# Four stacked graph layers on one core: layer 1's attention numbers as two more columns of a product, a key bias as a value column, and new lists for all engines

## The chip, the cores and the metric

The kernel runs on one core of a Trainium2 chip. The metric is the device time of one execution in microseconds (us), as a median of several runs. A core has a matrix engine (PE, with its weight loads shown as PEld), a vector engine (DVE), an activation engine (ACT), a general engine (POOL) and an engine (SP) that here only issues transfers between memory and the core. Each engine works through its own list in order and waits on semaphores for the others.

## The reference

Thirty-two graphs of 256 nodes with 256 features, each with its own 256 x 256 adjacency matrix, go through four layers. Each layer's result is added to its input and normalised per node.

```
# layer 0: attention with the adjacency as a factor
w   = adj * exp((x Wq' + bq)(x Wk' + bk)')          # 256 x 256
out = (w / rowsum(w)) (x Wv' + bv)
# layer 1: additive attention, two hops
sj, si = (x Wv + bv) aw[:d], (x Wv + bv) aw[d:]     # one number per node each
e   = leaky_relu(sj[None, :] + si[:, None] + ab, 0.2)
T   = adj * exp(e) ; T = T / rowsum(T)
out = relu(x Wk0 + T (x Wk1) + T (T x Wk2) + biases)
# layer 2: two hypergraph convolutions with a normalisation between
G   = H B^-1 H'  with H = (adj != 0) ;  D from H and adj's first row
out = D^-1 G norm(relu(D^-1 G x W1' + b1)) W2' + b2 + x
# layer 3: mean aggregation
out = relu([x, adj x / rowsum(adj)] W')
x   = layernorm(x + out)                             # after each layer
```

## The kernel before, in words

Everything of a graph fits the core, so there is no tiling beyond 128 rows: a 256 x 256 matrix is two tiles of 128 x 256. Products are made in a fast 32-bit matmul format. To keep accuracy each operand X is split into a high part X_hi and a low part X_lo, and a product is three matmuls per tile of depth (hi*hi, hi*lo, lo*hi): the helper `product` in line 1019 records most of them. A 256 x 256 product is twelve matmuls. The high part is written by ACT (`high_part`, line 442), the low part by DVE (`low_part`, line 757) or POOL (line 340).

The four layers of different graphs run at the same time, as a pipeline. Each engine has a function `tick(run, k)` that lists its steps by hand; `run(step, lag)` does the step for graph k - lag. `walk` runs the first ticks one by one, then a loop whose body holds four ticks (the buffers of small numbers rotate by four), then the last ticks one by one. So each engine jumps back once in four ticks: PE first between its ticks 6 and 7, DVE and POOL between their ticks 7 and 8, ACT between 8 and 9. There is one buffer for nearly everything, so a step of the next graph waits until the last reader of this one is done.

The steps that matter below, for one graph:

- Layer 0: xT_hi and xT_lo split the loaded transposed input xT. t (PE) multiplies it with Wq Wk', t_hi and t_lo split the result, sT makes the transposed scores, eT (ACT) exponentiates them, pT (POOL) multiplies with the loaded adjacency A0, pT_hi and pT_lo split, v makes the values, pv the weighted sum. z0 and stats0 (DVE), rs0 (POOL), x1 (ACT) add and normalise.
- The key bias adds a number per key to the scores. Before, sT adds it by two extra matmuls per tile with row_rep, a matrix whose columns all hold that weight vector.
- Layer 2's graph matrix is made early: HT and binv (DVE), HTb (ACT, four operations), gram (PE), G_hi, G_lo, dinv, and dT (PE), which transposes two columns of numbers.
- Layer 1: x1T transposes; si (PE) makes a row of numbers repeated over the partitions, sj (DVE) the other numbers by two products with a running sum; zs (ACT) and lk (DVE) make the leaky relu, e1, T, T_hi, T_lo the weights; y2, y1, y0 are the three products with Wk; z1 and z2 the hops, w1 and h1 (DVE) their scaling.
- Layer 2: uT, u, h, r, sqs, y, ss, hstat, yf, u2, z3. Layer 3: x3T, yb, ya, ag, z4, stats4, outp, and the store.

The stations on which PE waits are written into its steps, for example

```
            def gram(g, at, loaded):
                pe.wait_ge(s["HTb"], at())
                pe.wait_ge(s["z0"], at())
```

and SP reloads each input buffer when its last reader has finished, in the order that its list gives:

```
            def load_xT(m):
                sp.wait_ge(s["xT_lo"], m)
                load("xT", xT, ld_xT, m)
            def load_A0(m):
                sp.wait_ge(s["pT"], m)
                sp.wait_ge(s["HTw"], m)
                load("adjT", A0, ld_A0, m)
```

A1 waits for T of the graph before, A3 for its aT_lo, x for its z0, and the store for outp.

Of the kernel before, what the change touches and what calls it, by code (L numbers as in the profile page):

```python
# [5 lines left out]
F32 = mybir.dt.float32  # L6
# [8 lines left out]
G = 4  # L15
# [38 lines left out]
def build_graph_stack(nc, A):  # L54
# [10 lines left out]
    with ctx:  # L65
# [19 lines left out]
        sj_bc = sb("sj_bc", [P, D])  # L85
# [38 lines left out]
        sm = [sb(f"sm{g}", [P, 138]) for g in range(G)]  # L124
# [36 lines left out]
        def sjraw(g):  # L161
            return sm[g][:, 114:116]

# [33 lines left out]
        def tl(t):  # L197
# [5 lines left out]
        names = """xT_hi xT_lo xb t_ps t_hi t_lo sT_ps v_ps eT v_hi v_lo pT pT_hi pT_lo pv_ps inv0 z0  # L203
            st0 mv0 ve0 rs0 nb0 x1
            HT bsafe brec b_hi b_h b_lo HTw HTb G_ps G_hi G_lo dsafe drec dinv dT_ps wbc
            x1T_ps x1T_hi x1T_lo sjr sjc y2_ps y2_hi y2_lo si_ps zs lk e1 T T_hi T_lo y1_ps y0_ps y1 y0
# [9 lines left out]
        ld_qk, ld_score, ld_value, ld_layer1, ld_layer2, ld_layer3 = (  # L216
            sem("ld_qk"), sem("ld_score"), sem("ld_value"), sem("ld_layer1"), sem("ld_layer2"), sem("ld_layer3"))
# [26 lines left out]
        awj_col, awi_col = cols[:, 4:6], cols[:, 6:8]  # L244
        abv_col = cols[:, 8:10]
# [7 lines left out]
        def _(sp):  # L253
# [75 lines left out]
        def _(pool):  # L329
# [22 lines left out]
            def xb(g, at, loaded):  # L352
                pool.wait_ge(ld_x, loaded())
                pool.wait_ge(ld_value, 16 * 2)
                pool.tensor_tensor(x[:, :, :], x[:, :, :], bv_bc[:, None, :].to_broadcast([P, NT, D]), ALU.add)\
                    .then_inc(s["xb"], 1)
# [61 lines left out]
            def tick(run, k):  # L418
                run(xT_lo, 0)
                run(rs1, 2)  # L420
                run(xb, 0)
                run(rs2, 3)
                run(x2_lo, 2)
                run(yf_lo, 3)
                run(T, 1)
                run(T_lo, 1)
                run(pT, 0)
                run(u_lo, 2)
                run(pT_lo, 0)
# [10 lines left out]
        def _(act):  # L440
# [10 lines left out]
            def layer1_high():  # L451
                act.wait_ge(ld_layer1, 16 * 9)
                for k in range(K):
                    last = act.activation(wk_hi[:, :, k, :], st_kw[k], ACT.Copy)
# [10 lines left out]
            def xT_hi(g, at, loaded):  # L465
                act.wait_ge(ld_xT, loaded())
                freed(act, s["sT_ps"], at(1))
                freed(act, s["v_ps"], at(1))
# [44 lines left out]

            def y2_hi(g, at, loaded):
                act.wait_ge(s["y2_ps"], at())
                high_part(Y1[:, 0, :, 0:D], bank(1, 1), "y2_hi")

            def zs(g, at, loaded):
                act.wait_ge(s["si_ps"], at())
                act.wait_ge(s["sjc"], at())  # L520
                for t in range(NT):
                    last = act.activation(E1[:, t, :], bank(1, 0)[:, 0], ACT.Relu, bias=sj_col(g)[:, t:t + 1])  # L522
                last.then_inc(s["zs"], 1)
# [77 lines left out]
            def tick(run, k):  # L601
                run(xT_hi, 0)
                run(yb_hi, 4)
                run(G_hi_step, 1)
                run(ya_sb, 4)
# [3 lines left out]
                run(outp, 5)  # L609
                run(wbc, 1)  # L610
                run(x1T_hi, 1)
                run(x2, 2)
                run(x2_hi, 2)
                run(zs, 1)
                if k == 0:
                    act.wait_ge(p_done, 2)
# [680 lines left out]
```

## Time and profile before

| | |
|---|---|
| median of 3 runs | 1088.69 us (1088.07 to 1091.24) |
| the profiled execution: its time | 1089.51 us |
| its span, first to last instruction | 1087.7 us |
| mean granted clock of PE | 0.969 |
| busy: PE, DVE, ACT, POOL | 999.1, 812.8, 697.2, 667.1 us |
| matmuls | 7996 |

The span is what the trace covers; the time of the execution is 1.8 us longer. A granted clock of 1.00 is PE's full 2.4 GHz. A matmul's duration in the trace reaches from its start to the modelled end of its drain, so consecutive matmuls overlap; how fast they follow each other is read from their starts. In the timeline a row with "xN" joins N instructions, and its duration is from the first start to the last end.

### The profile page before, as it was taken

What the parts mean: (1) busy time and instruction counts of PE and PEld (TensorE: products, weight loads), DVE (VectorE), ACT (ScalarE), POOL (GpSimd) and SP (SyncE); (2) the same over time, 40 slices, a digit from 0 to 9 for tenths busy, and PEclk for the clock granted to TensorE, in tenths of its full rate; (3) what the DMA queues carried; (4) which work ended last, traced back from release to release, by engine and by line L of the source; (5) the groups of instructions that cost most, each with busy time, mean ns of one, the idle gap of its engine ahead of it and who ended that gap; (6) DMA issues with size and microseconds to landing.
All of it is one profiled execution on the core that took longest, in us unless ns stands there. A gap on an engine that the chain in (4) does not pass through costs nothing.

```text
span 1087.7 us, 22953 instructions
## 1 busy us (share of the span) xinstructions
PE 999.1 (92%) x7996; PEld 978.6 (90%) x7996; DVE 812.8 (75%) x3096; ACT 697.2 (64%) x1382; POOL 667.1 (61%) x713
## 2 busy tenths in 40 slices
PE   7788999899998999989999999989999899999974
PEld 6778999899998999989999999989999899999863
DVE  5667888777886788867888678868788768888743
ACT  3466667676665767656776566666667477676641
POOL 2357666666665666656767566657676566766541
PEclk9899999999998999999999899999999899999986
DMA  7011111111111111201112101112111111110000
GB/s 218 30 40 40 50 40 59 60 41 59 31 59 50 59 60 39 59 32 49 59 59 59 41 31 59 56 54 59 42 57 39 47 54 59 59 49 30 21 30 19
DMA packets 59098, 56.04 MB, mean 52 GB/s; under 512 B 6368, under 2 KB 58592, under 8 KB 58976
## 3 DMA queue, kind: packets, MB, share of 16 engines
q1 hardware_dynamic: 58976, 54.42, 16.3%
q8 instruction: 76, 1.25, 0.5%
q14 instruction: 46, 0.38, 0.1%
HBM read 46.02 MB, written 8.39 MB: 50 GB/s over the span
## 4 chain that ended last, share of the span: by engine, by line
PE 62%; DVE 25%; issue 7%; ACT 4%; POOL 1%; DVEq 0%; DMA 0%; ACTq 0%; SPq 0%; POOLq 0%
PE ps L1019 53%; PE ps L1083 4%; DVE sm L742 3%; DVE ps L881 2%; DVE RA L757 2%; DVE Z L886 2%; DVE Z L777 2%; PE ps L1123 1%; ACT E L522 1%; DVE K L858 1%; DVE S2s L912 1%; PE ps L1080 1%; ACT R L560 1%; PE ps L1032 1%; DVE ps L909 1%
## 5 line engine op out<-in xcount | busy, mean ns | idle before, releaser
L1019 PE MATMUL ps<-wk_hi,RA 128*128 128x256 f32 x768 | 162.2, 294 | 6.2 <-DVE K L858 6.2
L1019 PE MATMUL ps<-Y,RB 128*128 128x258 f32 x1152 | 156.1, 284 | 2.2 <-ACT R L537 0.7
L1019 PEld LDWEIGHTS ps<-Y,RB 128*128 128x128 f32 x1152 | 143.7, 189 | 3.1 <-issue 1.9
L1019 PEld LDWEIGHTS ps<-wk_hi,RA 128*128 128x128 f32 x768 | 131.1, 199 | 11.6 <-DVE K L858 11.6
L344 POOL TENSOR_TENSOR sm<-sm,minus_half 128x2 f32<-128x2 f32 x128 | 92.1, 720 | 79.6 <-DVE sm L753 79.6
L447 ACT ACTIVATE X<-Z,sm 128x256 f32<-128x256 f32 x192 | 104.3, 592 | 22.1 <-POOL sm L346 21.8
L1019 PE MATMUL ps<-wk_lo,RA 128*128 128x256 f32 x384 | 111.4, 290 | 0.0
L340 POOL TENSOR_TENSOR RL<-R,RH 128x1024 fp32r<-128x1024 f32 x32 | 77.2, 2413 | 52.9 <-ACT RH L442 52.9
L340 POOL TENSOR_TENSOR RB<-E,RB 128x512 fp32r<-128x512 f32 x64 | 82.8, 1294 | 39.1 <-ACT RB L442 39.1
L1019 PE MATMUL ps<-w_hi,RA 128*128 128x256 f32 x512 | 100.4, 288 | 4.0 <-DVE RA L757 4.0
L742 DVE BATCH_NORM_STATS2 sm<-Z 128x6 f32<-128x256 f32 x256 | 95.4, 415 | 1.2
L340 POOL TENSOR_TENSOR RY<-YF,RY 128x512 fp32r<-128x512 f32 x32 | 41.4, 1293 | 87.7 <-ACT RY L442 87.7
L1019 PE MATMUL ps<-w_hi,RH 128*128 128x258 f32 x256 | 74.8, 292 | 19.0 <-DVE S2s L912 19.0
L1019 PE MATMUL ps<-RB,w_hi 128*128 128x256 f32 x512 | 89.7, 278 | 1.1 <-POOL RB L340 1.1
L1019 PEld LDWEIGHTS ps<-w_hi,RA 128*128 128x128 f32 x512 | 84.3, 196 | 4.8 <-DVE RA L757 4.8
L757 DVE TENSOR_TENSOR Y<-ps,Y 128x512 fp32r<-128x512 f32 x96 | 65.7, 685 | 19.9 <-ACT Y L442 19.9
L522 ACT ACTIVATE E<-ps,sm 128x256 f32<-128x256 f32 x64 | 26.9, 471 | 82.4 <-PE ps L1019 82.4
L1019 PEld LDWEIGHTS ps<-RB,w_hi 128*128 128x128 f32 x512 | 77.4, 188 | 1.4 <-POOL RB L340 1.3
L442 ACT ACTIVATE Y<-ps 128x512 fp32r<-128x512 f32 x96 | 57.8, 602 | 30.6 <-PE ps L1019 29.8
L1019 PEld LDWEIGHTS ps<-wk_lo,RA 128*128 128x128 f32 x384 | 76.3, 199 | 0.0
L1019 PE MATMUL ps<-w_lo,RA 128*128 128x256 f32 x256 | 73.8, 288 | 0.0
L361 POOL TENSOR_TENSOR E<-E,A 128x512 f32<-128x512 f32 x32 | 41.4, 1292 | 51.5 <-ACT E L479 51.4
(180 smaller groups left out, 3182.6 us busy)
## 6 DMA issues: line engine op xcount, KB each, us to landing
A<-in_adjT SPq DMA_DIRECT2D x96, 256.0 KB, 2.8
xT<-in_xT SPq DMA_DIRECT2D x32, 256.0 KB, 2.7
x<-in_x SPq DMA_DIRECT2D x32, 256.0 KB, 3.1
out_x<-O SPq DMA_DIRECT2D x32, 256.0 KB, 3.3
st_w<-in_W2T SPq DMA_DIRECT2D x1, 512.0 KB, 6.1
st_w<-in_W1T SPq DMA_DIRECT2D x1, 512.0 KB, 6.6
st_w<-in_W3T SPq DMA_DIRECT2D x1, 512.0 KB, 7.0
st_bk<-in_bk SPq DMA_DIRECT2D x1, 384.0 KB, 6.3
```

The source lines that it names most:

```text
L340: pool.tensor_tensor(lo, full, hi.bitcast(F32), ALU.subtract).then_inc(s[done], 1)
L344: pool.tensor_tensor(rstd(l, g), veps(l, g), minus_half[:, :], ALU.pow).then_inc(s["rs" + l], 1)
L361: pool.tensor_tensor(E0[:, :, :], E0[:, :, :], A0[:, :, :], ALU.mult).then_inc(s["pT"], 1)
L442: act.activation(hi, full, ACT.Copy).then_inc(s[done], 1)
L447: last = act.activation(dst[:, t, :], src[:, t, :], ACT.Identity, bias=nbias(l, g)[:, t:t + 1], scale=rstd(l, g)[:, t:t + 1])
L522: last = act.activation(E1[:, t, :], bank(1, 0)[:, 0], ACT.Relu, bias=sj_col(g)[:, t:t + 1])
L742: last = dve.bn_stats(stats(l, g, t), src[:, t, :])
L757: dve.tensor_tensor(lo, full, hi.bitcast(F32), ALU.subtract).then_inc(s[done], 1)
L777: last = dve.scalar_tensor_tensor(Z0[:, t, :], ps[0][:, t, 0:D], rinv(0, g)[:, t:t + 1], x[:, t, :], ALU.mult, ALU.add)
L881: last = dve.scalar_tensor_tensor(bank(1, 0)[:, t], bank(1, 0)[:, t], rinv(1, g)[:, t:t + 1], R1[:, 2 + t, :], ALU.mult, ALU.add)
L1019: last = pe.matmul(out, lhs(k, a), rhs(k, b), start=(k == 0 and m == 0), stop=(k == kt - 1 and m == 2))
L1083: last = pe.matmul(bank(0, 1)[:, j], RA0[:, a, k, tl(j)], RB0[:, b, k], start=False, stop=(k == DT - 1 and m == 2))
```

## The change

- Layer 1's si and sj: both are products of x1 with a fixed vector. The two vectors become columns 257 and 258 of the third weight matrix Wk2, so y2's product makes both numbers for each node. scol (DVE) takes them out of the result and adds the constants; siT (PE) turns si into a row, by two transposes of a broadcast column. si and sj as steps go. zs reads siT's result and comes ahead of y2_hi; lk becomes two operations; y0 now waits for y2_lo instead of lk.
- Layer 0's key bias: its weight vector becomes a 257th column of the value weights, and a 258th column is zero. v is made first, ahead of t. ccol (ACT) takes the column, and eT adds it as a bias per partition, in two operations instead of one. row_rep and its four matmuls per graph go. sT's operands change sides.
- All engines' lists are written anew, SP's too. HTb moves from lag 0 to lag 1, y2 from lag 1 to lag 0 (the last step of PE's tick), A1's reload from lag 2 to lag 1, z4 from lag 4 to lag 3, u and x2b from lag 2 to lag 1, rs1 from lag 2 to lag 1.
- The preparation: the loads of the first tick are reordered (xT first, Wq after the value weights), the folds for row_rep, si and sj are replaced by smaller ones.

```diff
-        v_hi, v_lo = sb("v_hi", [P, DT, D], F32R), sb("v_lo", [P, DT, D], F32R)
-        wk_hi, wk_lo = sb("wk_hi", [P, DT, K, D], F32R), sb("wk_lo", [P, DT, K, D], F32R)
+        v_hi, v_lo = sb("v_hi", [P, DT, DY], F32R), sb("v_lo", [P, DT, DY], F32R)
+        wk_hi, wk_lo = sb("wk_hi", [P, DT, K, DY], F32R), sb("wk_lo", [P, DT, K, DY], F32R)
...
-            weights(ld_qk, (st_wq, tiles(A["Wq"])), (st_wk, tiles(A["Wkey"])))
             load("xT", xT, ld_xT, 0)
-            weights(ld_score, (bq_col, column(A["bq"], DT)), (bk_col, column(A["bkey"], DT)))
-            weights(ld_value, (st_vT, tiles(A["WvT"])), (bv_bc[:, :], A["bv"].partition_broadcast(P)))
+            weights(ld_score, (st_wk, tiles(A["Wkey"])), (bq_col, column(A["bq"], DT)), (bk_col, column(A["bkey"], DT)))
+            weights(ld_value, (st_vT, tiles(A["WvT"])))
+            weights(ld_qk, (st_wq, tiles(A["Wq"])))
+            weights(ld_bv, (bv_bc[:, :], A["bv"].partition_broadcast(P)))
...
             for k in range(B + 6):
+                reload(k, load_A0, 0)
+                reload(k, load_A1, 1)
+                reload(k, load_A3, 3)
+                turn(k, store, 6)
                 reload(k, load_xT, 0)
-                reload(k, load_A1, 2)
-                reload(k, load_A0, 0)
-                reload(k, load_A3, 3)
                 reload(k, load_x, 0)
-                turn(k, store, 6)
...
             def eT(g, at, loaded):
                 act.wait_ge(s["sT_ps"], at())
-                act.activation(E0[:, :, :], bank(0, 1), ACT.Exp, bias=bqbk[:, 0:1]).then_inc(s["eT"], 1)
+                act.wait_ge(s["ccol"], at())
+                for j in range(NT):
+                    last = act.activation(E0[:, j, :], bank(0, 1)[:, j], ACT.Exp, bias=c_col(g)[:, j:j + 1])
+                last.then_inc(s["eT"], 1)
...
             def v_hi_step(g, at, loaded):
                 act.wait_ge(s["v_ps"], at())
-                high_part(Y0[:, 0, :, 0:D], bank(0, 0), "v_hi")
+                act.activation(c_col(g), ps[0][:, :, D], ACT.Identity, bias=bqbk[:, 0:1]).then_inc(s["ccol"], 1)
+                high_part(Y0[:, 0, :, 0:D], ps[0][:, :, 0:D], "v_hi")
...
-            def sj(g, at, loaded):
...
+            def scol(g, at, loaded):
+                dve.wait_ge(s["y2_ps"], at())
+                dve.tensor_copy(si_col(g), ps[1][:, :, D + 1])
+                dve.tensor_scalar(sj_col(g), ps[1][:, :, D], e_const[:, 0:1], None, ALU.add)
+                dve.tensor_scalar(sj_fifth(g), ps[1][:, :, D], e_const[:, 0:1], 0.2, ALU.add, ALU.mult)\
+                    .then_inc(s["sjc"], 1)
...
             def sT(g, at, loaded):
                 pe.wait_ge(s["t_lo"], at())
                 for j in range(NT):
-                    for k in range(DT):
-                        pe.matmul(bank(0, 1)[:, j], row_rep[:, k, :], RA0[:, 0, k], start=(k == 0), stop=False)
...
+                    last = product(bank(0, 1)[:, j], lambda k, a: RB0[:, a, k, tl(j)], lambda k, b: RA0[:, b, k], DT)
...
             def pv(g, at, loaded):
                 pe.wait_ge(s["pT_lo"], at())
-                pe.wait_ge(s["v_lo"], at())
...
+            def t(g, at, loaded):
+                pe.wait_ge(s["v_lo"], at())
...
+            def siT(g, at, loaded):
+                pe.wait_ge(s["sjc"], at())
+                for j in range(NT):
+                    last = pe.transpose(ps[1][:, j, DY:DY + P], si_col(g)[:, j:j + 1].to_broadcast([P, P]), ident[:, :])
+                last.then_inc(s["siT_ps"], 1)
```

The lists after, with the lag of each step in brackets (the steps of the first ticks' preparation left out):

```
SP    A0(0) A1(1) A3(3) store(6) xT(0) x(0)
PE    v(0) uT(2) siT(1) u2(3) t(0) h(2) y0(1) sT(0) y1(1) x3T(3) z1(1) yb(3) pv(0) ya(3) z2(1)
      gram(0) y(2) x1T(0) ss(2) ag(3) dT(0) y2(0)
ACT   xT_hi(0) yb_hi(4) HTb(1) ya_sb(4) outp(5) G_hi(1) x1(1) x1T_hi(1) x2(2) wbc(1) x2_hi(2) yf_hi(3)
      v_hi(0) zs(1) u_hi(2) y2_hi(1) e1(1) t_hi(0) aT_hi(3) T_hi(1) x3(3) r(2) eT(0) y1_sb(1) x3T_hi(3)
      pT_hi(0) sq(2) r_hi(2) w1_hi(1)
DVE   v_lo(0) lk(1) z3(3) stats3(3) y2_lo(1) HT(0) t_lo(0) y0_sb(1) stats4(4) binv(0) x3T_lo(3) w1(1)
      sqs(2) z0(0) yb_lo(3) stats0(0) h1(1) stats1(1) G_lo(0) dinv(0) x1T_lo(0) hstat(2) x2b(1) yf(2)
      scol(0) z4(3) u(1)
POOL  xT_lo(0) rs2(3) x2_lo(2) yf_lo(3) xb(0) u_lo(2) T(1) rs3(3) T_lo(1) aT_lo(3) pT(0) pT_lo(0)
      rs4(4) w1_lo(1) r_lo(2) rs0(0) rs1(1)
```

Before, they were:

```
SP    xT(0) A1(2) A0(0) A3(3) x(0) store(6)
PE    t(0) si(1) y2(1) y0(1) uT(2) sT(0) u2(3) y1(1) v(0) z1(1) h(2) pv(0) x3T(3) z2(1) gram(0) yb(3)
      ya(3) y(2) dT(0) x1T(0) ss(2) ag(3)
ACT   xT_hi(0) yb_hi(4) G_hi(1) ya_sb(4) x1(1) outp(5) wbc(1) x1T_hi(1) x2(2) x2_hi(2) zs(1) t_hi(0)
      yf_hi(3) e1(1) y2_hi(1) T_hi(1) u_hi(2) eT(0) y1_sb(1) pT_hi(0) v_hi(0) HTb(0) aT_hi(3) w1_hi(1)
      x3(3) r(2) x3T_hi(3) r_hi(2) sq(2)
DVE   t_lo(0) z4(4) y2_lo(1) HT(0) u(2) x2b(2) binv(0) y0_sb(1) z3(3) stats3(3) v_lo(0) w1(1) stats4(4)
      z0(0) x3T_lo(3) stats0(0) h1(1) sqs(2) dinv(0) yb_lo(3) G_lo(0) stats1(1) sj(0) x1T_lo(0) hstat(2)
      yf(2) lk(0)
POOL  xT_lo(0) rs1(2) xb(0) rs2(3) x2_lo(2) yf_lo(3) T(1) T_lo(1) pT(0) u_lo(2) pT_lo(0) rs3(3)
      w1_lo(1) aT_lo(3) r_lo(2) rs4(4) rs0(0)
```

## Rows read from the trace of the kernel before

**Rows 1.** The page's first part: busy time, share of span, instructions.
```profile
PE 999.1 (92%) x7996; PEld 978.6 (90%) x7996; DVE 812.8 (75%) x3096; ACT 697.2 (64%) x1382; POOL 667.1 (61%) x713
```

**Rows 2.** Timeline of PE, one tick: start, duration, instruction, idle before and releaser.
```profile
563.08 0.38 PE L1117 MATMUL ps<-ident,sm 128*128 128x128 f32 x2
...
569.58 0.39 PE L1019 MATMUL ps<-wk_hi,RA 128*128 128x256 f32 x1 [0.22 <-DVE K L858]
...
571.13 1.58 PE L1019 MATMUL ps<-GB,RB 128*128 128x256 f32 x12
572.55 0.40 PE L1080 MATMUL ps<-RA,row_rep 128*128 128x256 f32 x2
...
577.27 0.28 PE L1019 MATMUL ps<-v_hi,RA 128*128 128x256 f32 x1
...
590.53 0.36 PE L1019 MATMUL ps<-w_hi,RH 128*128 128x258 f32 x1 [0.44 <-DVE S2s L912]
...
593.48 0.38 PE L1117 MATMUL ps<-ident,sm 128*128 128x128 f32 x2
```

**Rows 3.** Timelines of PE and DVE: an early gap, and around two jumps.
```profile
85.76 0.36 PE L1019 MATMUL ps<-w_hi,RH 128*128 128x258 f32 x1 [3.08 <-DVE S2s L912]
...
209.09 0.38 PE L1117 MATMUL ps<-ident,sm 128*128 128x128 f32 x2
...
213.83 0.48 PE L1019 MATMUL ps<-RA,qk_hi 128*128 128x256 f32 x1 [2.05 <-issue]
...
244.78 0.38 PE L1117 MATMUL ps<-ident,sm 128*128 128x128 f32 x2
...
253.59 0.88 DVE L762 SCALAR_TENSOR_TENSOR RB<-ps,qk_col,RB 128x256 fp32r<-128x256 f32 x2 [2.36 <-issue]
...
276.29 0.38 PE L1117 MATMUL ps<-ident,sm 128*128 128x128 f32 x2
```

**Rows 4.** Busy time by stretch: stretch, length, engines, PEclk, DMA share, GB/s.
```profile
84.00:90.00 6.00, 4.24 (x36) 4.27 (x37) 5.01 (x24) 1.92 (x4) 3.78 (x6) 1.00 0.26 87
214.00:221.00 7.00, 6.59 (x31) 6.29 (x32) 1.32 (x3) 2.24 (x6) 0.19 (x2) 0.52 0.03 6
```

**Rows 5.** Timeline of DVE, the tick of rows 2.
```profile
568.84 0.69 DVE L858 SCALAR_TENSOR_TENSOR K<-E,ps 128x512 f32<-128x512 f32 x1 [1.06 <-ACT E L522]
569.57 0.88 DVE L762 SCALAR_TENSOR_TENSOR RB<-ps,qk_col,RB 128x256 fp32r<-128x256 f32 x2
```

**Rows 6.** Timeline of ACT, the tick of rows 2.
```profile
567.96 0.84 ACT L522 ACTIVATE E<-ps,sm 128x256 f32<-128x256 f32 x2 [1.79 <-PE ps L1019]
...
577.47 0.60 ACT L537 ACTIVATE R<-ps 128x512 f32<-128x512 f32 x1 [2.00 <-PE ps L1019]
...
579.38 0.50 ACT L497 ACTIVATE HTb<-HT,sm 128x256 fp32r<-128x256 f32 x1
...
580.98 0.62 ACT L442 ACTIVATE RB<-A 128x512 fp32r<-128x512 f32 x1
```

**Rows 7.** Timeline of POOL, the tick of rows 2.
```profile
575.54 1.29 POOL L361 TENSOR_TENSOR E<-E,A 128x512 f32<-128x512 f32 x1 [0.82 <-ACT E L479]
```

**Rows 8.** Timeline of SP: issue, duration of the issue, transfer.
```profile
584.89 0.37 SPq L261 DMA_DIRECT2D A<-in_adjT  x1
...
586.00 0.47 SPq L309 DMA_DIRECT2D out_x<-O  x1
...
592.07 0.37 SPq L261 DMA_DIRECT2D xT<-in_xT  x1
592.48 0.47 SPq L261 DMA_DIRECT2D A<-in_adjT  x1
```

**Rows 9.** DMA issues of rows 8: size, us from issue to landing.
```profile
out_x<-O SPq DMA_DIRECT2D x1, 256.0 KB, 3.7
...
xT<-in_xT SPq DMA_DIRECT2D x1, 256.0 KB, 2.7
A<-in_adjT SPq DMA_DIRECT2D x1, 256.0 KB, 3.0
```

More of the change, by code:

```diff
@@ L202, in build_graph_stack @@
         stored = sem("stored")
-        names = """xT_hi xT_lo xb t_ps t_hi t_lo sT_ps v_ps eT v_hi v_lo pT pT_hi pT_lo pv_ps inv0 z0
+        names = """xT_hi xT_lo xb v_ps ccol v_hi v_lo t_ps t_hi t_lo sT_ps eT pT pT_hi pT_lo pv_ps inv0 z0
             st0 mv0 ve0 rs0 nb0 x1
             HT bsafe brec b_hi b_h b_lo HTw HTb G_ps G_hi G_lo dsafe drec dinv dT_ps wbc
-            x1T_ps x1T_hi x1T_lo sjr sjc y2_ps y2_hi y2_lo si_ps zs lk e1 T T_hi T_lo y1_ps y0_ps y1 y0
+            x1T_ps x1T_hi x1T_lo y2_ps sjc siT_ps zs lk y2_hi y2_lo e1 T T_hi T_lo y1_ps y0_ps y1 y0
             z1_ps den1 inv1 w1 w1_hi w1_lo z2_ps h1 z1n st1 mv1 ve1 rs1 nb1 x2
@@ L419, in tick @@
                 run(xT_lo, 0)
-                run(rs1, 2)
-                run(xb, 0)
                 run(rs2, 3)
@@ L453, in layer1_high @@
                 for k in range(K):
-                    last = act.activation(wk_hi[:, :, k, :], st_kw[k], ACT.Copy)
+                    last = act.activation(wk_hi[:, :, k, 0:D], st_kw[k], ACT.Copy)
                 last.then_inc(p_hi, 1)
@@ L512, in x1T_hi, with zs @@
                 high_part(RA1[:, 0], bank(1, 0), "x1T_hi")
-            def y2_hi(g, at, loaded):
[L515 to L523, printed above, removed]
+            def zs(g, at, loaded):
+                act.wait_ge(s["siT_ps"], at())
+                for t in range(NT):
+                    last = act.activation(E1[:, t, :].rearrange("p (b n) -> p b n", b=2), ps[1][:, :, DY:DY + P],
+                                          ACT.Relu, bias=sj_col(g)[:, t:t + 1])
+                last.then_inc(s["zs"], 1)
+            def y2_hi(g, at, loaded):
+                act.wait_ge(s["lk"], at())
+                high_part(Y1[:, 0, :, 0:D], ps[1][:, :, 0:D], "y2_hi")
             def e1(g, at, loaded):
@@ L603, in tick @@
                 run(yb_hi, 4)
+                run(HTb_step, 1)
+                run(ya_sb, 4)
+                run(outp, 5)
                 run(G_hi_step, 1)
-                run(ya_sb, 4)
                 run(x1, 1)
@@ L661, in split @@
                 return dve.tensor_tensor(lo, full, hi.bitcast(F32), ALU.subtract)
-            dve.wait_ge(ld_score, 16 * 2)
+            for half in (v_hi, v_lo):
+                dve.memset(half[:, :, D + 1:DY].bitcast(F32), 0.0)
+            dve.wait_ge(ld_score, 16 * 3)
             dve.wait_ge(p_const, 1)
@@ L1066, in _, with v @@
             pe.wait_ge(p_const, 3)
-            def t(g, at, loaded):
+            def v(g, at, loaded):
                 pe.wait_ge(s["xT_lo"], at())
                 freed(pe, s["wbc"], at(1))
+                vw = (v_hi, v_lo)
+                for j in range(NT):
+                    last = product(ps[0][:, j, 0:DY], lambda k, a: RA0[:, a, k, tl(j)], lambda k, b: vw[b][:, k, :], DT)
+                last.then_inc(s["v_ps"], 1)
+            def t(g, at, loaded):
+                pe.wait_ge(s["v_lo"], at())
                 qk = (qk_hi, qk_lo)
@@ L1078, in sT @@
                 for j in range(NT):
-                    for k in range(DT):
-                        pe.matmul(bank(0, 1)[:, j], row_rep[:, k, :], RA0[:, 0, k], start=(k == 0), stop=False)
-                    for k in range(DT):
-                        for m, (a, b) in enumerate(((0, 0), (0, 1), (1, 0))):
-                            last = pe.matmul(bank(0, 1)[:, j], RA0[:, a, k, tl(j)], RB0[:, b, k],
-                                             start=False, stop=(k == DT - 1 and m == 2))
-                last.then_inc(s["sT_ps"], 1)
-            def v(g, at, loaded):
-                pe.wait_ge(s["t_lo"], at())
-                vw = (v_hi, v_lo)
-                for j in range(NT):
-                    last = product(bank(0, 0)[:, j], lambda k, a: RA0[:, a, k, tl(j)], lambda k, b: vw[b][:, k, :], DT)
-                last.then_inc(s["v_ps"], 1)
+                    last = product(bank(0, 1)[:, j], lambda k, a: RB0[:, a, k, tl(j)], lambda k, b: RA0[:, b, k], DT)
+                last.then_inc(s["sT_ps"], 1)
             def weighted(layer, weights, values):
@@ L1252, in tick @@
                 run(h, 2)
+                run(y0, 1)
+                run(sT, 0)
+                if k == 0:
+                    fold_layer1()
+                run(y1, 1)
+                run(x3T, 3)
+                run(z1, 1)
+                if k == 3:
+                    pe.wait_ge(p_done, 7)
+                run(yb, 3)
                 run(pv, 0)
```

231 lines of the change are left out of this document (97 added, 134 removed).

## The prediction

> **What bounds the kernel now.** First the busy shares: PE works 92% of the span [rows 1], and every other engine less. So a step's price is what it puts on PE, or what it makes PE wait. Next PE's timeline. The transposes dT come once per graph, so the distance between two of them is one tick: 563.08 to 593.48 is 30.4 us. In it PE stops twice: y0 waits for lk (0.22 us idle), y for sqs (0.44) [rows 2]. A stop costs more than its idle time, since the array drains and refills: y0's twelve matmuls take 1.55 us from 569.58, the next twelve 1.42 [rows 2]. With about 0.25 for that at each, the stops cost 1.15 and PE's own work is 29.25. A matmul of 256 columns is 0.118 (1.42/12).
>
> Then the ticks that differ. Each engine's loop jumps back every fourth tick. Where PE jumps, dT to dT is 35.7 (209.09 to 244.78); where DVE jumps, one tick on, it is 31.5 (to 276.29) [rows 3]. PE stands 2.05 behind its jump [rows 3], and for 7 us more runs at clock 0.52, between its levels of 1.2 and 2.4 GHz, 31 matmuls in 6.59 us [rows 4]. DVE stands 2.36 behind its own [rows 3]. That is six ticks of each kind, 16 plain ones, three for filling, a head and a tail.
>
> **The change, part by part.** *PE's work.* sT loses its four row_rep matmuls, si its six: 10 x 0.118 = 1.18 less a tick. siT adds two transposes; dT's two take 0.38 with the drain [rows 3], so about 0.22. Two more columns in 24 matmuls are under 1% of them, which I leave out. PE's work becomes 28.3.
>
> *Other engines' work.* DVE loses sj's two 256-column products and their small followers, gains scol's three two-column operations, and has lk cut in two: 0.69 becomes about 0.88, as another operation of two pieces [rows 5]. It stays below PE. ACT gains ccol, about 0.2, and eT becomes two pieces: 0.84, as zs's two [rows 6]. ccol hides under PE's uT and u2; eT's growth stands in the loop below.
>
> *The order: waits on PE.* From v's start I add steps along the new list: 1.43 per product of twelve, 0.2 from PE's last column to an engine that waits (577.27 to 577.47 at y1_sb [rows 2, 6]), 0.15 from an engine back to PE. t waits for v_lo, which DVE reaches after u: 4.5, just when PE is there. h waits for siT, then zs (0.84), u_hi (about 0.6, as y1_sb) [rows 6] and u_lo (1.29, as pT [rows 7]): 0.2 late. z1 waits for y1_sb (0.60), with only x3T's 0.44 between y1 and z1 where v's 1.42 stood: 0.55 late. scol waits for y2, the tick's last product, with z4, u and v_lo, hence t, queued behind it on DVE; by my list DVE gets there 0.3 after y2, so this costs 0 to 0.3, and I take 0. The old stops at y0 and y go: by the list y2_lo and sqs are ready a good half microsecond early or more; if not, they cost at most today's 1.15. PE alone would then reach gram at 21.4 (sT ends at 11.85; y1, x3T, the 0.55 and five products follow) and close the tick at 29.2.
>
> *The order: SP's queue.* Here I part from that sum. SP now issues A0, A1, A3, store, xT. A0's reload waits for pT of the graph in work, and the four behind it wait with it, though their own conditions are long met. So five transfers of 256 KB leave in one burst after pT, xT last. ACT's xT_hi waits for xT, and behind it in ACT's list stand yb_hi and HTb, for which gram waits, and ya_sb, outp, G_hi, x1. Before, xT went out first in SP's tick (592.07, with A1 0.41 behind it [rows 8]) and had most of a tick to land.
>
> When does the fifth land? The trace has no burst of five. xT alone takes 2.7; A1, behind it, lands 3.0 after its own issue, so 3.4 after xT's; in a burst of three, from 584.89, the store lands at 586.00 + 3.7, 4.8 after the first issue [rows 8, 9]. Extrapolated, 0.7 for each further transfer gives 5.5, and 1.05 gives 6.9. If transfers did not hold each other up at all, four issues of 0.41 and 2.7 would give 4.35. I take 5.7, near the lower extrapolation, because the burst of three was issued with 0.3 of slack inside and contains a write.
>
> The loop is then: v to sT on PE 11.85; 0.2, eT 0.84, pT 1.29 and hand-overs, so pT ends at 14.3; the burst 5.7, 20.0; xT_hi and yb_hi 0.52 each (consecutive ACT operations overlap a little), HTb 1.60 from 579.38 to 580.98 and its end 0.1 [rows 6], hand-overs 0.2: 22.95. gram starts there, 1.55 behind PE, and gram, y, x1T, ss, ag, dT, y2 take 7.8: **30.75** a tick, 0.35 more than now. With 4.35 for the burst it would be 29.4, with 6.9 it would be 31.95.
>
> The Trainium skill has a rule that speaks against the change (DMA: Bandwidth & Descriptors, Queues, rings and completion order): transfers issued from one engine use the same rings in order, and a completion is signalled only after every earlier write of its DMA engine. By that rule xT waits out all four; the landings above, 2.7, 3.4, 4.8, agree. The same page's fit (Anatomy of one DMA), a fixed 2.0 us and bytes at 436 GB/s, would land the fifth at an estimated 5.0; by it the tick would be 30.05 and the time about 1090.
>
> *The jumps.* DVE's jump falls between u and v_lo, and t waits for v_lo with nothing to spare: 2.3 late instead of the 1.1 of today (31.5 against 30.4), 6 x 1.15 = +6.9. PE's costs what it does today, but today it swallows y0's stop: 6 x 0.4 = +2.4. ACT's jump lies before xT_hi, where ACT waits anyway.
>
> *Head and tail.* In the first tick v, v_hi and v_lo come ahead of t: 12 matmuls at 0.21 (6.59/31, the slow clock [rows 4]), 0.6 and 0.69 for ACT and DVE, hand-overs 0.6: +4.4. row_rep's fold goes, but mm_qk waits for Wq, now sixth on SP; I take +4 (between 2 and 6). The three filling ticks are short of y, ag and two transfers of the burst: -1.3. The tail has y2 and scol ahead of siT but shorter waits later: +0.5, give or take 2.
>
> *Sum.* 28 ticks x 0.35 = +9.8; no store yet in two of them, -1.4; +6.9; +2.4; +4; -1.3; +0.5: +20.9. The profiled execution took 1089.5, its span 1087.7 and 1.8 around it; it lies 0.8 above the median of 1088.7. From the median: 1109.6, say **1109**.
>
> **The rivals.** *The burst hides.* ACT comes to xT_hi after w1_hi, which follows z1 (done at 15.65), w1 on DVE (about 1.3, two small operations and a pair of 0.88 [rows 5]) and takes 0.6 itself: about 17.7. From there to gram is 2.95, so gram has 0.75 to spare, and if xT lands within 4.1 of pT it never waits: the tick is 29.2, 28 x -1.2 = -33.6, with the other terms -21, 1068. For it: xT's own 2.7. Against it: the growing landings [rows 9]. The plain tick is shorter than today's below a landing of 5.3, the whole below 5.0.
>
> *The clock falls.* My tick has a gap of 1.5 at gram, and one of 2.3 at t where DVE jumps. PE's jump costs 35.7 - 30.4 = 5.3, of which 2 is the gap, so a fall costs up to 3.3. Six of them make 20: 1129. For it: behind PE's jumps the clock falls [rows 4]. Against it: a gap of 3.08 at 85.76 [rows 3] left it at 1.00 in the six us around it [rows 4]. The Trainium skill's page TensorE: Matmul & The Clock Gate (HAM oscillation) warns of recurring idle gaps after which the clock drops; the trace bears it out for the jumps, not for the single gap.
>
> *It cancels.* With a burst of 5.0 the tick's gain of 0.35 is eaten by jumps and head: within 3 us of now.
>
> **How the numbers follow.** xT's loop gates the tick: 0.57, nearly all of it slower. The burst hides, or nearly: 0.26, faster. The clock falls besides: 0.10, slower. It cancels: 0.07. A change of 0.3% (3.3 us) is about what a measurement of this kernel can tell. That makes faster 0.27, same 0.08, slower 0.65. The burst's upper end, 6.9, would give 1143; I cut the range at 1132, as I hold that end for unlikely, and start it at 1066, the hidden burst with a little to spare. The forecast's own range is 1092 to 1132.
>
> **What would show it.** In the profile after: ACT idle before xT_hi, ended by xT's DMA, 31 times, near 2 us each; PE idle before gram, released by HTb; xT's landing well above 2.7. z1 should show a short wait on y1_sb, and t one of over 2 us where DVE jumps. sT should be 12 matmuls, siT two transposes. If ACT's idle before xT_hi is missing, the burst hid and the step on SP's queue is wrong. If gram waits for something else, or PE stops elsewhere by more than half a microsecond, my list sum is. A dT distance of 29.2 decides for the first rival, 30.75 for me.

## The result and the profile after

The changed kernel takes **1151.46 us** (median of 4 runs, 1150.5 to 1161.57) against 1088.38 for the kernel before on the same chip (1087.22 to 1091.24): a ratio of 1.060, 95% interval 1.055 to 1.065. The forecast was 1109, with 1132 as its upper end. The profiled execution took 1150.5, its span is 1148.5, 60.8 more than before.

The page of the kernel after: busy times and, from its part 4, the chain that ended last.

```profile
PE 995.2 (87%) x7736; PEld 966.5 (84%) x7736; DVE 778.4 (68%) x2966; ACT 706.3 (61%) x1446; POOL 674.5 (59%) x713
...
PE 59%; DMA 13%; ACT 9%; issue 6%; POOL 5%; SPq 5%; DVE 3%; ACTq 0%; DVEq 0%; POOLq 0%
PE ps L1014 52%; DMA xT<-in_xT 12%; PE ps L1021 4%; POOL E L362 4%; SPq L261 3%; ACT E L481 2%; ACT HTb L501 2%; ACT HTb L502 2%; PE ps L1108 1%; ACT Y L443 1%; SPq L310 1%; PE ps L1027 1%; PE ps L1183 1%; PE ps L1102 1%; ACT RA L443 1%
```

PE makes 260 matmuls less than before [rows 1] and is yet busy for nearly as long, in part because a matmul at a lower clock lasts longer: the mean granted clock is 0.952 over 1148.5 us, against 0.969 over 1087.7, so an estimated 55 us of full clock are missing (1148.5 x 0.048), where it was 34 before. The load of xT, one transfer of 256 KB a graph, is 12% of the chain. The waits of the kernel after (engine, line and tile that waited, for whom: total, times, longest):

```profile
ACT RA L443 <- DMA xT<-in_xT: 96.7, 32, 4.3
...
PE ps L1021 <- ACT HTb L502: 62.9, 30, 3.3
```

Both are waits that the forecast named: ACT in front of xT_hi, and gram on PE for HTb, which stands behind xT_hi on ACT. One tick shows the loop. PE's timeline after, from one gram to the next (ss, on L1183, marks the tick from here on):

```profile
322.67 1.22 PE L1021 MATMUL ps<-HTb,HT 128*128 128x258 f32 x8 [2.06 <-ACT HTb L502]
327.03 0.50 PE L1183 MATMUL ps<-ones,S2s 128*128 128x1 f32 x4
...
344.78 1.71 PE L1014 MATMUL ps<-Y,RB 128*128 128x258 f32 x12 [0.30 <-issue]
354.11 1.22 PE L1021 MATMUL ps<-HTb,HT 128*128 128x258 f32 x8 [1.93 <-ACT HTb L502]
359.98 0.50 PE L1183 MATMUL ps<-ones,S2s 128*128 128x1 f32 x4
```

POOL, SP and ACT in the same tick, from their timelines: pT, the burst, xT_hi and HTb.

```profile
343.58 1.27 POOL L362 TENSOR_TENSOR E<-E,A 128x512 f32<-128x512 f32 x1 [1.73 <-ACT E L481]
```
```profile
344.88 1.39 SPq L261 DMA_DIRECT2D A<-in_adjT  x3
346.32 0.47 SPq L310 DMA_DIRECT2D out_x<-O  x1
346.83 0.47 SPq L261 DMA_DIRECT2D xT<-in_xT  x1
```
```profile
351.35 0.63 ACT L443 ACTIVATE RA<-xT 128x512 fp32r<-128x512 f32 x1 [2.89 <-DMA xT<-in_xT]
...
353.56 0.50 ACT L502 ACTIVATE HTb<-HT,sm 128x256 fp32r<-128x256 f32 x1
```

From gram at 322.67 pT ends after 22.18 us (344.85); xT_hi can start 6.50 later (351.35); HTb releases gram another 2.76 later (354.11). That makes 31.44. The forecast had 22.1, 5.7 and 2.95, together 30.75.

Gram at 322.67 starts behind an idle time of 2.06, the one at 354.11 behind 1.93. The next two lines are stretches of the kernel after that start at these two grams (columns as in [rows 4]):

```profile
322.60:328.60 6.00, 5.93 (x50) 5.93 (x51) 5.08 (x23) 4.42 (x10) 3.00 (x5) 1.00 0.01 3
354.00:361.00 7.00, 6.89 (x45) 6.89 (x46) 4.57 (x22) 3.91 (x9) 3.01 (x5) 0.76 0.01 2
```

Behind the first the clock is 1.00, behind the second its mean is 0.76, a part of the stretch at 1.2 GHz and the rest at 2.4, and the tick that ends at 359.98 is 32.95 long. Of the 16 plain ticks eight are like this (32.84 to 33.54), and eight take 30.79 to 31.58; their mean is 32.24. Where DVE jumps, PE stands twice, at t and at gram:

```profile
269.34 0.50 PE L1014 MATMUL ps<-RA,qk_hi 128*128 128x256 f32 x2 [2.18 <-DVE Y L757]
...
289.66 1.31 PE L1021 MATMUL ps<-HTb,HT 128*128 128x258 f32 x8 [1.90 <-ACT HTb L502]
295.53 0.50 PE L1183 MATMUL ps<-ones,S2s 128*128 128x1 f32 x4
```

These six ticks take 33.78 to 37.61, 35.91 in the mean; the six in which PE jumps take 35.22. The same columns for two whole ticks, the plain one up to 359.98 and one in which DVE jumps:

```profile
327.03:359.98 32.95, 30.73 (x242) 30.13 (x241) 24.06 (x93) 21.84 (x45) 22.54 (x24) 0.95 0.15 49
395.63:433.24 37.61, 32.06 (x242) 31.44 (x241) 24.04 (x93) 21.95 (x45) 22.42 (x24) 0.91 0.14 43
```

What the clock took from a tick can be estimated as its length times what the granted clock lacks of 1.00: some 1.7 us in the first, 3.4 in the second. Added up over the ticks, that is 13.7 us in the sixteen plain ones, 13.7 in the six in which DVE jumps and 6.8 in the six in which PE jumps. Before, it was 17.1 in those of PE's jump and nothing in the others.

In the 31st tick no further xT is loaded, and there gram does not wait:

```profile
1039.26 0.50 PE L1183 MATMUL ps<-ones,S2s 128*128 128x1 f32 x4
1064.17 1.12 PE L1021 MATMUL ps<-HTb,HT 128*128 128x258 f32 x8
1068.43 0.51 PE L1183 MATMUL ps<-ones,S2s 128*128 128x1 f32 x4
```

It takes 29.17, the 29.2 that the forecast gave PE's list alone.

### The profile page after: what moved, and what is told of

The parts are those of the page before. It is cut to its first block, busy times and chain, and to the rows that moved or that the text cites. A ratio compares the mean times of both kernels' runs of the same rounds, so it can differ in the third digit from the quotient of the medians.

```text
span 1148.5 us, 22323 instructions
## 1 busy us (share of the span) xinstructions
PE 995.2 (87%) x7736; PEld 966.5 (84%) x7736; DVE 778.4 (68%) x2966; ACT 706.3 (61%) x1446; POOL 674.5 (59%) x713
## 4 chain that ended last, share of the span: by engine, by line
PE 59%; DMA 13%; ACT 9%; issue 6%; POOL 5%; SPq 5%; DVE 3%; ACTq 0%; DVEq 0%; POOLq 0%
PE ps L1014 52%; DMA xT<-in_xT 12%; PE ps L1021 4%; POOL E L362 4%; SPq L261 3%; ACT E L481 2%; ACT HTb L501 2%; ACT HTb L502 2%; PE ps L1108 1%; ACT Y L443 1%; SPq L310 1%; PE ps L1027 1%; PE ps L1183 1%; PE ps L1102 1%; ACT RA L443 1%
## 5 line engine op out<-in xcount | busy, mean ns | idle before, releaser
L1014 PE MATMUL ps<-Y,RB 128*128 128x258 f32 x1152 | 161.8, 290 | 15.6 <-issue 11.1
L1014 PE MATMUL ps<-wk_hi,RA 128*128 128x256 f32 (+1 forms) x768 | 157.7, 288 | 1.8 <-DVE RA L757 1.3
L1014 PE MATMUL ps<-wk_lo,RA 128*128 128x256 f32 (+1 forms) x384 | 108.8, 283 | 0.0
L1014 PE MATMUL ps<-RA,RB 128*128 128x256 f32 x768 | 102.5, 283 | 4.8 <-POOL RA L341 2.9
L1014 PEld LDWEIGHTS ps<-RA,RB 128*128 128x128 f32 x768 | 96.0, 190 | 5.8 <-POOL RA L341 3.6
L1014 PE MATMUL ps<-RB,w_hi 128*128 128x256 f32 x512 | 97.1, 292 | 2.4 <-POOL RB L341 1.3
L742 DVE BATCH_NORM_STATS2 sm<-Z 128x6 f32<-128x256 f32 x256 | 95.7, 416 | 2.3
L1021 PE MATMUL ps<-HTb,HT 128*128 128x258 f32 x256 | 41.7, 308 | 62.9 <-ACT HTb L502 62.9
L1021 PEld LDWEIGHTS ps<-HTb,HT 128*128 128x128 f32 x256 | 34.5, 200 | 69.0 <-ACT HTb L502 69.0
L757 DVE TENSOR_TENSOR RA<-ps,RA 128x512 fp32r<-128x512 f32 x64 | 44.2, 691 | 64.5 <-ACT RA L443 64.5
L1014 PE MATMUL ps<-w_lo,RH 128*128 128x258 f32 x256 | 80.3, 314 | 0.0
```

Of the source, the lines that this page charges most:

```text
L742: last = dve.bn_stats(stats(l, g, t), src[:, t, :])
L757: dve.tensor_tensor(lo, full, hi.bitcast(F32), ALU.subtract).then_inc(s[done], 1)
L1014: last = pe.matmul(out, lhs(k, a), rhs(k, b), start=(k == 0 and m == 0), stop=(k == kt - 1 and m == 2))
L1021: last = pe.matmul(out, lhs(k), rhs(k, b), start=(k == 0 and b == 0), stop=(k == kt - 1 and b == 1))
```

## The experiments

My theory after this reading: xT, last of a burst of five, gates gram through ACT's list; the rest of the loss is DVE's jump in front of v_lo, and a clock that falls behind the gaps. The rivals: that the new lists themselves or the longer products are slow, and that a late xT costs by itself, not through what stands behind it.

**1. xT first on SP, as before.**

```diff
             for k in range(B + 6):
+                reload(k, load_xT, 0)
                 reload(k, load_A0, 0)
...
                 turn(k, store, 6)
-                reload(k, load_xT, 0)
```

> The changed kernel with one edit: on SP, xT is issued first in each tick, as before the change, and not behind A0, A1, A3 and the store. Theory 1 (gram waits for HTb, HTb stands behind xT_hi on ACT, and xT_hi waits for a transfer that leaves last in a burst of five after pT): ACT's wait for xT goes, gram starts on time, the plain tick falls from 31.4 to 29.2 us and, with the gap at gram gone, the clock no longer falls after it; by the terms of the prediction about 1067 us. Theory 2 (the new lists have other waits as tight, and the one at gram only hides them): another wait takes its place, the plain tick stays over 30.4, and the time stays over 1088 us.

Measured: 1069.79, ratio to before 0.984 (0.978 to 0.990). The plain tick is 29.2, and neither ACT's wait for xT nor gram's for HTb is left.

**2. HTb ahead of xT_hi on ACT, SP's list as in the change.**

```diff
-                run(xT_hi, 0)
                 run(yb_hi, 4)
                 run(HTb_step, 1)
+                run(xT_hi, 0)
```

> The changed kernel with one edit: on ACT, yb_hi and HTb come ahead of xT_hi; SP's order stays, so xT still leaves last in the burst. Theory 1: xT lands as late as now (some 6.5 us after pT), ACT waits for it less, but gram doesn't, so the plain tick is about 29.2 and the time 1067 to 1075 us. Theory 3 (the burst itself costs, by contention or by loads that come late elsewhere): the time stays over 1110 us.

Measured: 1063.0, ratio 0.981 (0.976 to 0.986); plain tick 29.2. xT still lands 4.5 after its issue, and ACT still waits for it, in this kernel's waits:

```profile
ACT RA L443 <- DMA xT<-in_xT: 32.7, 29, 2.5
```

So a late xT by itself costs nothing. What costs is HTb behind it.

**3. xT second on SP, right behind A0.**

```diff
                 reload(k, load_A0, 0)
+                reload(k, load_xT, 0)
                 reload(k, load_A1, 1)
...
                 turn(k, store, 6)
-                reload(k, load_xT, 0)
```

> The changed kernel with one edit: on SP, xT is issued second, right behind A0, and A1, A3 and the store follow it. A0 still waits for pT, so the five still leave together. Theory 1 (the place in the burst is what costs): xT lands about 3.4 us after the burst's first issue, 3 us earlier than now and before ACT comes to it, so the plain tick is 29.2 and the time within 5 us of the kernel with xT first. Theory 3 (the burst as a whole costs): the time stays over 1110 us.

Measured: 1063.01, ratio 0.980 (0.975 to 0.985). The burst is the same and is still issued behind pT; only xT's place in it is another. SP and ACT in one tick of this run:

```profile
449.24 0.37 SPq L261 DMA_DIRECT2D A<-in_adjT  x1
449.66 0.47 SPq L261 DMA_DIRECT2D xT<-in_xT  x1
```
```profile
452.73 0.62 ACT L443 ACTIVATE RA<-xT 128x512 fp32r<-128x512 f32 x1
```

xT_hi starts 3.49 after the burst's first issue and waits for nothing. The tick is 29.19 (431.46 to 460.65 in PE's timeline).

**4 and 5. xT third, and xT fourth** (one run each), to read how the landing grows with the place. The reload is moved behind A1's, and behind A3's.

> The changed kernel with one edit: on SP, xT is issued third (A0, A1, xT, A3, store). One look, for where xT lands and what that does to the tick. Theory 1: from its second place (3.4 us after the burst's first issue) to its fifth (6.5) each place costs about 1.0, so third is 4.4; gram can bear about 4.1 to 4.4, so the plain tick is 29.2 to 29.5. Theory 3 (the length of the burst, not the place, sets the landing): 6.5 as now and a tick of 31.4.

> The changed kernel with one edit: on SP, xT is issued fourth (A0, A1, A3, xT, store). Theory 1: it lands about 5.4 us after the burst's first issue, gram is about 1.1 late, the plain tick is 30.3. Theory 3: 6.5 and 31.4 as now.

Measured: 1093.86 and 1130.86. Both miss the expectation. With xT third the plain ticks are 29.5 to 30.9 (30.3 in the mean, 29.2 to 29.5 were expected), with xT fourth 31.5 in the mean (30.3 expected). SP and ACT with xT third, then with xT fourth:

```profile
460.45 0.88 SPq L261 DMA_DIRECT2D A<-in_adjT  x2
461.38 0.47 SPq L261 DMA_DIRECT2D xT<-in_xT  x1
```
```profile
466.42 0.63 ACT L443 ACTIVATE RA<-xT 128x512 fp32r<-128x512 f32 x1 [2.39 <-DMA xT<-in_xT]
```
```profile
445.19 1.40 SPq L261 DMA_DIRECT2D A<-in_adjT  x3
446.63 0.47 SPq L261 DMA_DIRECT2D xT<-in_xT  x1
```
```profile
451.34 0.63 ACT L443 ACTIVATE RA<-xT 128x512 fp32r<-128x512 f32 x1 [2.58 <-DMA xT<-in_xT]
```

From the burst's first issue to xT_hi it is 3.49 in the tick shown of the second place, where ACT does not wait, 5.97 in that of the third and 6.15 in that of the fourth, against 6.47 in the fifth. One tick says little, so the table has each transfer's landing after the burst's first issue, as a median over the 26 full bursts of five in each kernel:

| | 1st | 2nd | 3rd | 4th | 5th |
|---|---|---|---|---|---|
| xT second | 2.68 | **3.45** (xT) | 5.68 | 6.37 | 7.11 |
| xT third | 2.68 | 3.40 | **5.47** (xT) | 6.15 | 6.99 |
| xT fourth | 2.69 | 3.44 | 5.54 | **6.24** (xT) | 6.94 |
| the change | 2.77 | 3.49 | 5.16 | 5.89 | **6.67** (xT) |

In the tick of the change shown above, the times from each issue to its landing are, in the order of issue:

```profile
A<-in_adjT SPq DMA_DIRECT2D x1, 256.0 KB, 2.9
A<-in_adjT SPq DMA_DIRECT2D x1, 256.0 KB, 3.2
A<-in_adjT SPq DMA_DIRECT2D x1, 256.0 KB, 4.1
out_x<-O SPq DMA_DIRECT2D x1, 256.0 KB, 4.3
xT<-in_xT SPq DMA_DIRECT2D x1, 256.0 KB, 4.5
```

So a landing goes by the place in the burst and not by which transfer has it. Each place costs some 0.7 us, but from the second to the third it is 1.7 to 2.2. Gram's total wait for HTb is 0, 27.5, 54.4 and 62.9 us.

**6. SP's new list alone, in the kernel before.**

```diff
-                reload(k, load_xT, 0)
-                reload(k, load_A1, 2)
                 reload(k, load_A0, 0)
+                reload(k, load_A1, 1)
                 reload(k, load_A3, 3)
-                reload(k, load_x, 0)
                 turn(k, store, 6)
+                reload(k, load_xT, 0)
+                reload(k, load_x, 0)
```

> The kernel before the change with the SP list of the change (A0, A1 with lag 1, A3, store, xT, x) and nothing else. Theory 1: xT leaves last after pT here too and lands 6.5 us after pT's end, but ACT comes to xT_hi 10.5 us after pT's end (576.83 to 587.40 in the trace of before), so nothing waits: the time is that of before, 1088 us within 4. Theory 3 (this order of loads is bad by itself): 20 us or more slower than before.

Measured: 1086.52, ratio 1.002 (0.999 to 1.004). The time is the expected one, but ACT does wait, which was not expected: in this run's waits it stands for xT nearly as often as in the change, and much more than in the kernel before (once, 3.6):

```profile
ACT RA L442 <- DMA xT<-in_xT: 76.3, 31, 4.0
```

(A1's lag has to move with the order, as in the change. With A1 left at lag 2 behind A0 the engines would wait for each other: A0's load waits for a pT, on POOL a T stands ahead of that pT, and that T waits for that A1.)

There HTb comes seven steps before the end of ACT's list, which xT_hi opens, and has a whole tick's room. It takes both halves of the change to lose this time: a late xT without HTb close behind it costs nothing (runs 2 and 6), and HTb in its new place without a late xT costs nothing either (runs 1 and 3).

**7. DVE's jump moved, in the change.** The loop's body begins seven steps later, so that the jump lies between t_lo and y0_sb instead of between u and v_lo; no step changes its place in DVE's sequence.

```diff
             def tick(run, k):
-                run(v_lo_step, 0)
-                run(lk, 1)
-                run(z3, 3)
-                run(stats3, 3)
-                run(y2_lo, 1)
-                run(HT_step, 0)
-                run(t_lo, 0)
...
-                run(y0_sb, 1)
+                run(y0_sb, 2)
...
+                run(u, 2)
+                run(v_lo_step, 0)
...
+                run(t_lo, 0)
-            walk(dve, B, tick, 5, load_lags=(0,))
+            walk(dve, B, tick, 6, load_lags=(0,))
```

> The changed kernel with DVE's list turned: the loop's body begins at y0_sb and ends with t_lo, so that DVE's jump lies between t_lo and y0_sb and no longer between u and v_lo; the sequence of DVE's operations is the same. SP's order stays that of the change. Theory 4 (DVE's jump holds t up by 2.1 us, and of that gap comes a fall of PE's clock): the six ticks of 34 to 38 us come down to the plain tick's 31.4 to 33, 2.1 to 4 us each, 15 to 25 us in all, so 1127 to 1137 us. Rival (those ticks are long because of gram alone): no change, 1151 us.

Measured: 1131.43, ratio 1.042 (1.037 to 1.047), 20 less than the change.

**8 to 10. Edits together, and no loops at all.** Run 8 is run 3 with run 7's edit, run 9 adds run 2's edit, run 10 is run 3 with every tick of every engine written out in place of the loop of four.

> The two edits together: xT's reload second on SP, right behind A0's, and DVE's loop begun seven steps later, so that its jump lies between t_lo and y0_sb. If the transfer's place and DVE's jump are separate causes, as I hold, their gains add up: xT second alone gave 1063, and its six ticks with DVE's jump were 32.9 us against 29.2, so six times 3.7 = 22 us are to be had, 1041 (1036 to 1048). The rival: the jump, wherever it lies, makes the engine late, and some wait behind it takes the place of the one at t: then no more than 5 us, 1058 or above.

> The run above, and HTb and yb_hi ahead of xT_hi in ACT's list as well. With xT second, ACT no longer waits for it in a plain tick, so by my theory the second protection adds nothing: within 4 us of the run above. The rival, that the early HTb is worth something of its own (G_hi and x1 behind it come sooner), would show 5 us or more less.

> xT second on SP, and every engine's loop written out in full, so that no engine jumps at all (the program is some five times as long). If the six long ticks of PE (31.0 against 29.2) and the six of DVE (32.9 against 29.2) are the price of the jumps, they fall away: 1063 - 6 x 1.8 - 6 x 3.7 = 1030 (1024 to 1037). The rival: the instructions of a long straight program have to be fetched as well, and each engine stands for them elsewhere: then idle time with no releaser is spread over the ticks, and the time is 1055 or above.

Measured: 1040.07, ratio 0.957 (0.952 to 0.961); 1038.99, ratio 0.956 (0.952 to 0.961); and 1027.3, ratio **0.947** (0.942 to 0.953), the fastest version here. In run 8 the only ticks that differ are PE's, from its timeline:

```profile
452.69 0.50 PE L1182 MATMUL ps<-ones,S2s 128*128 128x1 f32 x4
458.52 0.36 PE L1013 MATMUL ps<-v_hi,RA 128*128 128x258 f32 x1 [2.09 <-issue]
...
485.74 0.50 PE L1182 MATMUL ps<-ones,S2s 128*128 128x1 f32 x4
```

They take 31.1 to 33.1; all others take 29.1 to 29.3 until the pipeline empties. Without loops all 29 ticks from the third on take 29.1 to 29.9. The gains add up as separate causes should: 88 us for xT's place, 23 for DVE's jump, 13 for the jumps that are left, of which only PE's show in run 8's ticks. The Trainium skill (Runtime: NRT & Kernel Launch, Instruction fetch mechanics) says that a taken branch breaks the sequential prefetch and that straight code streams with little cost. The runs agree as far as they go: idle times of 1.5 to 2.1 us "<-issue" behind PE's jumps in runs 3 and 8, and none in their place without them. That the idle time is the fetching itself no trace here shows.

**11. Ten matmuls put back into run 3,** as idle work whose results are overwritten.

```diff
                 for j in range(NT):
+                    for again in range(2):
+                        pe.matmul(bank(0, 1)[:, j], RB0[:, 0, 0, tl(j)], RA0[:, 0, 0], start=True, stop=True)
...
                 for j in range(NT):
+                    for again in range(3):
+                        pe.matmul(ps[1][:, j, 0:DY], RA1[:, 0, 0, tl(j)], wk[0][:, 0, K - 1, :], start=True, stop=True)
```

> xT second on SP, with ten matmuls of 256 columns a tick that PE did before and the change takes away put back as idle work: four in front of sT's products and six in front of y2's, whose results are overwritten, so that the output stays the same. If the shorter tick is PE's own work, as the prediction's sum has it (10 x 0.118 = 1.18 us), the plain tick goes from 29.2 to 30.4 and the time from 1063 to 1099 (1094 to 1102). The rival: the gain comes from the two old stops at y0 and y that the new order takes away, not from the matmuls; then the extra work runs partly in slack and the time stays below 1085.

Measured: 1101.2, ratio 1.016 (1.008 to 1.023). The shortest plain ticks are 30.4, as 957.82 to 988.20:

```profile
957.82 0.50 PE L1187 MATMUL ps<-ones,S2s 128*128 128x1 f32 x4
976.69 1.70 PE L1014 MATMUL ps<-Y,RB 128*128 128x258 f32 x12 [0.30 <-issue]
988.20 0.50 PE L1187 MATMUL ps<-ones,S2s 128*128 128x1 f32 x4
```

So the 38 us between the two runs are the removed matmuls (10 x 0.118 x 32 = 37.8). The new lists without them are some 13 slower than the old (1101 against 1088), even with xT in a good place.

**12. The gap at gram filled, in the change.**

```diff
             def gram(g, at, loaded):
-                pe.wait_ge(s["HTb"], at())
                 pe.wait_ge(s["z0"], at())
+                for again in range(12):
+                    pe.matmul(ps[0][:, 0, 0:D], wk[0][:, 0, 0, 0:P], wk[0][:, 0, 0, 0:D], start=True, stop=True)
+                pe.wait_ge(s["HTb"], at())
```

> The kernel after with one addition: while PE waits for HTb before gram, it makes twelve idle matmuls of 256 columns (12 x 0.118 = 1.4 us) into the output bank of gram, which gram then overwrites; the output stays the same. This separates the two things that I hold to have made the change dearer than forecast, the late landing of xT and the fall of PE's clock behind the gap. If the clock falls because PE stands for about 2 us at gram in each tick, then with a gap of some 0.5 us left it falls in few of the ticks: the ticks keep the length that xT's loop gives, 31.3 to 31.6, the eight plain ones of about 33.2 lose 1.7 each and the six with DVE's jump up to 2 each, so the time goes from 1151 to between 1125 and 1140, by more work. The rival: the fall has another cause (the jumps, or the wait at t), and the idle matmuls change nothing or come on top: 1148 to 1165.

Measured: 1136.31, ratio to before 1.045 (1.041 to 1.050), 15 less than the change by 384 matmuls more. PE's timeline, then a stretch from the gram at 323.14 on:

```profile
320.97 1.58 PE L1093 MATMUL ps<-wk_hi 128*128 128x256 f32 x12
323.14 1.22 PE L1021 MATMUL ps<-HTb,HT 128*128 128x258 f32 x8 [0.59 <-ACT HTb L502]
327.51 0.50 PE L1185 MATMUL ps<-ones,S2s 128*128 128x1 f32 x4
```
```profile
323.14:329.14 6.00, 6.00 (x50) 6.00 (x51) 5.03 (x23) 4.42 (x9) 3.02 (x5) 1.00 0.01 3
```

The loop's length is nearly as before: from A0's issue to xT_hi it is 6.55 in this tick (313.83 to 320.38), though SP issued xT later in the burst. But no plain tick is over 32.01 any more, the clock is 1.00 in all sixteen, and their mean is 31.53 instead of 32.24. The granted clock of the whole run rises from 0.952 to 0.971.

## Why the prediction was right in kind and wrong in size

**The order of SP's queue** was the step that decided, and it was right: ACT waits before xT_hi 32 times, gram waits for HTb, and the tick falls to PE's 29.2 when xT goes earlier (runs 1 and 3) or HTb does not wait behind it (run 2). The first rival, that the burst hides, is false here; its condition was a landing within 4.1 of pT, and 6.5 was measured. *The mis-sized term is the landing.* I took 5.7, near the lower extrapolation of 5.5; 6.5 is nearer the upper one of 6.9. Runs 3 to 5 show that neither extrapolation describes it: the 0.7 a transfer holds for every place but the third, which lies 1.7 to 2.2 behind the second. The burst of three had a sign of it (2.7, 3.4, 4.8). Over the 28 ticks the loop's 0.69 too little (31.44 against 30.75) makes 19 us.

The Trainium skill's rule (DMA: Bandwidth & Descriptors, Queues, rings and completion order), that a completion is signalled only after every earlier write of its DMA engine, agrees with the order: in all these bursts the five land in the order of their issue. Why the third is so late no run here shows. The estimate of 5.0, from the same page of the Trainium skill (Anatomy of one DMA), was too low by 1.5; the Trainium skill gives that fit for a transfer that the general engine issues, and here SP issues five.

**The clock** was the larger miss, and it is the step that failed: the sum priced the gaps at gram and at t at their own length and put the clock's fall behind them at nothing. The fall stood only as a rival with 0.10, priced as six falls. I held a single gap of 3.08 with no fall [rows 3] against it. In the trace after, gaps of some 2 us come in every plain tick, and the clock falls behind half of them. By the estimate above, the falls cost 13.7 us in the plain ticks and 13.7 in those of DVE's jump, 27 us for which the sum had nothing.

That the gap is the cause is shown by run 12, where filling it with idle work removes the falls from the plain ticks. Runs 4 and 5 agree, without idle work: with xT third gram's gaps in the plain ticks are 1.4 us at most and none of the sixteen ticks has a fall, with xT fourth they are 1.3 to 2.6 and three have one, in the change 1.4 to 2.5 and eight. So the two misses hang together: the forecast had a gap of 1.55, the later landing made it 2.03 in the mean, and where these runs have shorter gaps they have fewer falls.

The Trainium skill (TensorE: Matmul & The Clock Gate, HAM oscillation) warned of the right thing, recurring gaps and not a single one. But in its example the gaps are longer than the work between them; here gaps of some 2 us in ticks of some 31 were followed by a fall in half of the ticks.

**The jumps.** DVE's jump was put in the right place (t waits 2.1 to 2.3 for v_lo, [rows 3]) and sized too small. Against a plain tick of 29.2 it costs 3.5 in run 3 (mean 32.7), since the clock falls there too, in five of the six (in the kernel after, its mean is 0.76 in the seven us from t's start at 269.34 on); I had 2.3. Run 7's 20 us are six times 3.3. PE's jump was sized too large: 35.2 against 36.45, 3.0 above the plain tick where before it was 5.3 [rows 3]. Right behind it the clock falls in three of the six ticks, to a mean of 0.76 (229 to 236), and stays at 1.00 in the others; before, it fell in all six, to 0.52 in the one shown [rows 4].

**Head and filling.** I had +4 and -1.3. The first ss, in the third tick, came 7.2 later than before (96.60 against 89.36). The first dT is 2.6 later (40.47 against 37.86), less than forecast; the rest is in the filling ticks, where t waits 1.2 to 1.4 for v_lo and z2 1.2 for w1_lo. My reading, which no run tests, is that no other graph's work covers these steps yet. All variants with the new lists have it (ss at 95.7 to 100.4, against 89.4).

**PE's own list** was right in its sum: 29.17 measured, 29.2 forecast, and run 11 puts 1.2 back for ten matmuls. Its parts were off in opposite ways, which is luck: PE is busy for 28.87 us of that tick and stops for 0.30, where I had 28.3 of work and 0.75 of stops. The old stops at y0 and y are gone as forecast. z1 stands 0.30 where I had 0.55; the profile gives it to no releaser, but y1_sb on ACT ends 0.1 before z1 starts.

Term by term, measured less forecast on the span: plain ticks 16 x (32.24 - 30.75) + 1.4 for the two without a store = +25, of which run 12 gives about 11 (16 x 0.71) to the clock, the estimate 13.7, and the rest is the landing; DVE's jump ticks 6 x (35.91 - 33.0) = +17; PE's 6 x (35.22 - 36.45) = -7; the 31st tick -1.6; head and filling +4.5; tail +0.5. That is +39 of the 40 that were missing. Of the 17 the estimate gives 13.7 to the clock, and the loop's 0.69 a tick makes 4 more. Run 12 fills gram's gap only, so t's falls stay, and it takes 0.79 off each of these ticks.

## What to carry to other kernels

When an in-order engine issues several transfers behind one wait, the one that a critical step needs should be among the first, or the step's followers should not stand behind its consumer; here the first two places cost nothing, and each later one did. A gap on PE that recurs each tick can be dearer than its length, because the clock may fall behind it: here behind half of the gaps of some 2 us, and behind none when they were 1.4 at most. That price belongs into the sum, not only into a rival. A loop's jump belongs where its engine is ahead; if the program may grow, writing the loops out was cheaper still here (1027 against 1040).

## What the runs showed of the hardware that was not expected

- Five transfers of 256 KB issued at 0.5 us distance, in four orders: the second lands 3.4 to 3.5 us after the first issue, the third 5.2 to 5.7, the fourth 5.9 to 6.4, the fifth 6.7 to 7.1 (medians). From the second to the third it is two to three times the step between the others.
- Idle matmuls in a gap of 2 us made the kernel 15 us faster (1151.5 to 1136.3) while the loop that bounds the tick stayed nearly as it was (6.47 and 6.55 from A0's issue to xT_hi).
- The price of a jump of PE was 5.4 a tick before (35.8 against 30.4), 2.2 to 3.0 in runs 3 and 8 and 0 without loops. Before, PE stood 1.7 to 2.3 behind the jump and another 0.4 to 1.7 some 3 us later, and the clock fell in all six ticks; in runs 3 and 8 it stood once, 1.5 to 2.1, and the clock fell in one and in three of the six.
